# Cross-attention scores computed as keys by queries, with the softmax across partitions

## The diff under test

The scores are computed with the context rows on partitions: a fill is now two blocks of 128 context rows by 2 x 128 queries. ScalarE copies each block out of PSUM with the mask as its bias. VectorE takes the maximum over the 16 blocks, TensorE turns that 128x256 tile, VectorE reduces it to a row maximum and writes it on a diagonal, and TensorE spreads it over the partitions. VectorE subtracts it from the scores, ScalarE takes the exponential, GpSimd adds the blocks up, TensorE sums over partitions by a product with ones, and VectorE takes the reciprocal of 128x256. The probabilities are not turned any more, and their halves have a ring of 4 buffers in place of 3. A pair's first scores come before the pair's value fills, which stand between the scores and the value products. The mask is turned once for both batches.

```diff
+            def add_probs(h, groups):
+                for k in groups:
+                    pool.wait_ge(exp_done, CH * h + k + 1)
+                    for r in ((1,) if k == 0 else (2 * k, 2 * k + 1)):
+                        if r > 1:
+                            pool.wait_ge(sum_step, GR * h + r - 1)
+                        pool.tensor_tensor(a.acc[:, :], prob(0) if r == 1 else a.acc[:, :], prob(r), ALU.add).then_inc(sum_step, 1)
+                    if k == CH - 1:
+                        pool.wait_ge(sum_step, GR * h + GR - 1)
+                        pool.tensor_tensor(a.acc[:, 0:2 * SEQ], a.acc[:, 0:2 * SEQ], a.acc[:, 2 * SEQ:4 * SEQ],
+                                           ALU.add).then_inc(sum_step, 1)
...
+            def copy_scores(h, fills):
+                for u in fills:
+                    act.wait_ge(scores_filled, GR * h + u + 1)
+                    if h:
+                        act.wait_ge(pt_lo, GR * (h - 1) + u + 1)
+                        act.wait_ge(sum_step, GR * (h - 1) + max(u, 1))
+                    for q in range(2):
+                        i, at = 2 * u + q, slice(q * 2 * SEQ, (q + 1) * 2 * SEQ)
+                        n = h // KVH * SB + i
+                        ins = act.activation(prob(u)[:, at], A[u % 3][:, at], ACT.Identity, bias=a.mask_bias[:, n:n + 1])
+                    ins.then_inc(scores_copied, 1)
+            def copy_max(h):
+                act.wait_ge(norm_moved, MOVES * h + SPREAD)
+                act.activation(a.rb[:, :], A[0][:, 0:2 * SEQ], ACT.Copy).then_inc(mb_ready, 1)
+            def exp(h, k):
+                act.wait_ge(shifted, CH * h + k + 1)
+                act.activation(prob(2 * k, 2), prob(2 * k, 2), ACT.Exp, scale=SCALE).then_inc(exp_done, 1)
+            def hi_p(h, groups):
                 for r in groups:
...
+                    act.wait_ge(exp_done, CH * h + r // 2 + 1)
+                    if GR * h + r >= RING:
+                        act.wait_ge(pv_done, GR * h + r - RING + 1)
+                    act.activation(a.pt_hi[:, r % RING, :], prob(r), ACT.Copy).then_inc(pt_hi, 1)
...
+                hi_v(p, 6)
+                hi_wo(2 * first)
+                hi_v(p, 7)
+                hi_p(first, (4, 5))
+                hi_k(second, (0,))
+                hi_p(first, (6, 7))
+                hi_k(second, (1,))
+                hi_wv(after)
+                hi_k(second, (2, 3))
                 hi_wk(after)
-                hi_wv(after)
...
                 elif after < HEADS:
...
+                    hi_k(after, (0,))
+                    hi_wo(2 * first + 1)
+                    copy_max(second)
+                    exp(second, 0)
+                    hi_k(after, (1,))
+                    hi_p(second, (0, 1))
+                    exp(second, 1)
+                    hi_p(second, (2,))
+                    hi_k(after, (2,))
+                    hi_p(second, (3,))
+                    exp(second, 2)
+                    hi_p(second, (4, 5))
+                    exp(second, 3)
                     hi_k(after, (3,))
+                    hi_q(after)
+                    hi_p(second, (6, 7))
...
+            def find_max(h, ot_of=None):
+                for u in range(1, GR):
+                    dve.wait_ge(scores_copied, GR * h + u + 1)
+                    if u > 1:
+                        dve.wait_ge(max_step, GR * h + u - 1)
+                    elif h:
+                        dve.wait_ge(norm_moved, MOVES * (h - 1) + SUMMED)
+                    dve.tensor_tensor(a.acc[:, :], prob(0) if u == 1 else a.acc[:, :], prob(u), ALU.max).then_inc(max_step, 1)
+                    if u == 3 and ot_of is not None:
+                        lo_ot(ot_of)
+                dve.wait_ge(max_step, GR * h + GR - 1)
+                dve.tensor_tensor(a.acc[:, 0:2 * SEQ], a.acc[:, 0:2 * SEQ], a.acc[:, 2 * SEQ:4 * SEQ], ALU.max).then_inc(max_step, 1)
+            def row_max(h):
+                dve.wait_ge(norm_moved, MOVES * h + TURNED)
+                dve.tensor_reduce(a.rowmax[:, :], A[2][:, 0:2 * SEQ].rearrange("p (j s) -> p j s", j=2), AX.X,
+                                  ALU.max).then_inc(norm_made, 1)
+                dve.wait_ge(norm_made, MADES * h + ROWMAX)
                 for j in range(2):
...
+                    dve.tensor_scalar(a.rb[:, j * SEQ:(j + 1) * SEQ], t.ident[:, :], a.rowmax[:, j:j + 1],
+                                      None, ALU.mult).then_inc(norm_made, 1)
+            def shift(h, k):
+                dve.wait_ge(mb_ready, h + 1)
+                blocks = prob(2 * k, 2).rearrange("p (i s) -> p i s", i=4)
+                dve.tensor_tensor(blocks, blocks, bc(a.rb[:, :].rearrange("p (i s) -> p i s", i=1), 1, 4),
+                                  ALU.subtract).then_inc(shifted, 1)
             def inverse_sum(h):
...
+                dve.wait_ge(norm_moved, MOVES * h + SUMMED)
+                dve.reciprocal(a.rb[:, :], A[1][:, 0:2 * SEQ]).then_inc(norm_made, 1)
+            def lo_p(h, groups):
                 for r in groups:
                     dve.wait_ge(pt_hi, GR * h + r + 1)
...
+                    if GR * h + r >= RING:
+                        dve.wait_ge(pv_done, GR * h + r - RING + 1)
+                    dve.tensor_tensor(a.pt_lo[:, r % RING, :], prob(r), a.pt_hi[:, r % RING, :].bitcast(F32),
+                                      ALU.subtract).then_inc(pt_lo, 1)
             def scale_out(h):
...
+                dve.wait_ge(pv_done, GR * h + GR)
+                dve.wait_ge(norm_made, MADES * h + INVERSE)
+                b = h // KVH
+                dve.scalar_tensor_tensor(OT, PVB[:, 0:2 * SEQ], a.any_valid[:, b:b + 1], a.rb[:, :], ALU.mult,
+                                         ALU.mult).then_inc(ot_ready, 1)
...
+            def scores(h, fills):
+                for u in fills:
+                    if u == 0:
+                        pe.wait_ge(q_lo, h + 1)
+                    pe.wait_ge(k_lo, CH * h + (CH if h % KVH == 0 else u // 2 + 1))
+                    if u >= 3:
+                        pe.wait_ge(scores_copied, GR * h + u - 2)
+                    elif h:
+                        pe.wait_ge(norm_made, MADES * (h - 1) + INVERSE)
+                    for q in range(2):
+                        s = slice((2 * u + q) * P, (2 * u + q + 1) * P)
+                        mm = split3(pe, A[u % 3][:, q * 2 * SEQ:(q + 1) * 2 * SEQ],
+                                    [((a.k_hi[:, s], a.k_lo[:, s]),
+                                      (a.q_hi[:, :, :].rearrange("p j s -> p (j s)"), a.q_lo[:, :, :].rearrange("p j s -> p (j s)")))],
+                                    True, True)
+                    mm.then_inc(scores_filled, 1)
+            def turn_max(h):
+                pe.wait_ge(max_step, GR * h + GR)
                 for j in range(2):
...
+                    mm = pe.transpose(A[2][:, j * SEQ:(j + 1) * SEQ], a.acc[:, j * SEQ:(j + 1) * SEQ], t.ident[:, :])
+                mm.then_inc(norm_moved, 1)
+            def broadcast_max(h):
+                pe.wait_ge(norm_made, MADES * h + DIAG)
+                pe.matmul(A[0][:, 0:2 * SEQ], t.ones[:, :], a.rb[:, :], start=True, stop=True).then_inc(norm_moved, 1)
+            def broadcast_sum(h):
+                pe.wait_ge(sum_step, GR * h + GR)
+                pe.matmul(A[1][:, 0:2 * SEQ], t.ones[:, :], a.acc[:, 0:2 * SEQ], start=True, stop=True).then_inc(norm_moved, 1)
+            def weigh_values(h, groups):
                 ds = slice(h % 2 * HD, (h % 2 + 1) * HD)
...
+                for r in groups:
+                    if r == 0:
+                        pe.wait_ge(v_lo, FILLS * (h // 2 + 1))
+                        if h:
+                            pe.wait_ge(ot_lo, h)
                     pe.wait_ge(pt_lo, GR * h + r + 1)
                     pairs = []
                     for q in range(2):
                         i, at = 2 * r + q, slice(q * 2 * SEQ, (q + 1) * 2 * SEQ)
                         pairs.append(((values(i, 1, True)[:, 0, ds], values(i, 1, False)[:, 0, ds]),
...
+                                      (a.pt_hi[:, r % RING, at], a.pt_lo[:, r % RING, at])))
+                    split3(pe, PVB[:, 0:2 * SEQ], pairs, r == 0, r == GR - 1).then_inc(pv_done, 1)
...
+            turn_mask()
+            sum_valid()
             for p in range(PAIRS_OF_HEADS):
                 first, second, after = 2 * p, 2 * p + 1, 2 * p + 2
-                scores(first)
-                project_k(second, range(3))
-                weigh_values(first, between=lambda: project_k(second, (3,)), turning=after == KVH)
-                scores(second, between=lambda: project_out(first, 0))
+                scores(first, range(GR))
+                for f in range(FILLS):
+                    project_v(p, f)
+                    if f == 0:
+                        turn_max(first)
+                    if f == 1:
+                        broadcast_max(first)
+                    if f == 2 and p:
```

(275 more changed lines are left out.)

293 lines of the change are left out of this document (78 added, 215 removed).

## The computation

```python
q = (text_hidden @ Wq)...      # 16 query heads of 128
k = (vision_tokens @ Wk)...    # 8 key heads, each used by 2 query heads
v = (vision_tokens @ Wv)...
scores = jnp.einsum('bhtd,bhsd->bhts', q, k) / scale
scores = jnp.where(mask, scores, -jnp.inf)
attn = jnp.nan_to_num(jax.nn.softmax(scores, axis=-1), nan=0.0)
out = jnp.einsum('bhts,bhsd->bhtd', attn, v)
x = x + out.transpose(0, 2, 1, 3).reshape(B, T_text, N_HEADS * HEAD_DIM) @ Wo
```

## Baseline

| | |
|---|---|
| time, median of 3 runs | 2022.08 us (2021.75 to 2022.91) |
| the profiled execution: its own time, its span | 2023.75 us, 2021.8 us |
| mean granted TensorE clock | 0.985 |
| busy over the span: PE, VectorE, ScalarE, GpSimd | 96%, 62%, 44%, 43% |
| hi copy of a 128x512 fill out of PSUM (ScalarE, line 376) | 32 times, 600 ns |
| its lo remainder (VectorE, line 551) | 32 times, 692 ns |
| one reciprocal of 128x128 (VectorE, line 1346) | 953 ns |
| waits of TensorE in 100 to 690 us that name the context's DMA | 12.3 us in all, 5 times |
| waits of TensorE in the same stretch for the lo probabilities | 7.7 us in all, 16 times |

### One profiled run, no edit

One profiled execution on the slowest core, in us unless ns is written; L12 is line 12 of the kernel. 1 busy time (PEld: TensorE's weight loads), 2 busy tenths in 40 slices (PEclk: granted clock), 3 DMA queues, 4 the chain that ended last, 5 costly groups with the idle time before them and its releaser, 6 DMA issues. The chain is left out here.

```text
span 2021.8 us, 35206 instructions
## 1 busy us (share of the span) xinstructions
PE 1941.7 (96%) x13398; PEld 1789.4 (89%) x13398; DVE 1250.4 (62%) x2224; ACT 899.3 (44%) x1364; POOL 877.2 (43%) x448
## 2 busy tenths in 40 slices
PE   7999999789999996899999989999999999999998
PEld 6989889578989976899999888999999999999998
DVE  5353443445454466787887877666666666666664
ACT  4343443334343453555555544444444444444442
POOL 0111112011111222656555555666666666666664
PEclk9999999989999998999999989999999999999999
DMA  7311111211101123445488389999999999999990
GB/s 224 100 32 43 37 37 45 71 58 39 51 27 37 43 83 89 125 141 146 139 184 203 82 160 181 181 188 196 183 191 192 187 192 191 187 189 194 186 183 21
DMA packets 336309, 254.55 MB, mean 126 GB/s; under 512 B 52389, under 2 KB 327143, under 8 KB 336137
## 3 DMA queue, kind: packets, MB, share of 16 engines
q1 hardware_dynamic: 336136, 252.25, 59.9%
HBM read 251.14 MB, written 1.05 MB: 125 GB/s over the span
## 5 line engine op out<-in xcount | busy, mean ns | idle before, releaser
L1610 POOL TENSOR_TENSOR f_w_lo<-f_wt,f_w_hi 128x1024 fp32r<-128x1024 f32 x198 | 537.1, 2713 | 312.4 <-ACT f_w_hi L1606 308.3
L70 PE MATMUL bank<-t_xn_hi,f_w_hi 128*128 128x256 f32 (+1 forms) x2120 | 599.2, 283 | 7.6 <-DVE f_w_lo L1222 2.6
L71 PE MATMUL bank<-t_xn_lo,f_w_hi 128*128 128x256 f32 (+1 forms) x2120 | 595.8, 281 | 0.0
L72 PE MATMUL bank<-t_xn_hi,f_w_lo 128*128 128x256 f32 (+1 forms) x2120 | 595.6, 281 | 0.0
L70 PEld LDWEIGHTS bank<-t_xn_hi,f_w_hi 128*128 128x128 f32 (+1 forms) x2120 | 402.6, 190 | 14.5 <-issue 2.8
L71 PEld LDWEIGHTS bank<-t_xn_lo,f_w_hi 128*128 128x128 f32 (+1 forms) x2120 | 402.5, 190 | 5.1
L72 PEld LDWEIGHTS bank<-t_xn_hi,f_w_lo 128*128 128x128 f32 (+1 forms) x2120 | 402.1, 190 | 0.0
L1606 ACT ACTIVATE f_w_hi<-f_wt 128x1024 fp32r<-128x1024 f32 x297 | 314.0, 1057 | 81.0 <-DVE f_wt L1596 80.9
L1596 DVE STREAM_TRANSPOSE f_wt<-f_nat 128x512 f32<-128x512 f32 x396 | 245.7, 678 | 0.0
L1795 DVE TENSOR_TENSOR f_sgc<-bank,r_comb 128x256 f32<-128x256 f32 x99 | 42.0, 424 | 257.8 <-ACT bank L1711 253.3
L1711 ACT ACTIVATE bank<-bank 128x256 f32<-128x256 f32 x99 | 36.4, 368 | 336.8 <-PE bank L72 336.7
(11 more groups left out here) (304 smaller groups left out, 4160.7 us busy)
## 6 DMA issues: line engine op xcount, KB each, us to landing
f_nat<-in_L_ffn_w SPq DMA_DIRECT2D x352, 256.0 KB, 6.7
f_rows<-in_L_attn_in_proj_w SPq DMA_DIRECT2D x264, 128.0 KB, 2.9
m_nat_c<-in_L_attn_out_proj_w SPq DMA_DIRECT2D x32, 512.0 KB, 4.1
f_cols<-in_L_ffn_w SPq DMA_DIRECT2D x32, 512.0 KB, 11.4
f_rows<-in_L_ffn_w SPq DMA_DIRECT2D x32, 512.0 KB, 11.4
a_w_nat<-in_L_xattn_Wo SPq DMA_DIRECT2D x31, 512.0 KB, 3.7
f_cols<-in_L_ffn_w SPq DMA_DIRECT2D x32, 384.0 KB, 8.4
f_nat<-in_L_ffn_shared_w SPq DMA_DIRECT2D x44, 256.0 KB, 6.6
```

The costliest lines, as they stand in the source:

```text
L70: pe.matmul(out, sh, mh, start=first and i == 0, stop=False)
L71: pe.matmul(out, sh, ml, start=False, stop=False)
L72: mm = pe.matmul(out, sl, mh, start=False, stop=last and i == n - 1)
L1610: return eng.tensor_tensor(f.w_lo[:, at.par, w, :], f.wt[:, at.par, w, :], f.w_hi[:, at.par, w, :].bitcast(F32), ALU.subtract)
```

## Forecast, written ahead of the run

TensorE was taken as the limit, busy 49.45 of 50.00 us; 2022 less 44 us of net work saved plus 39 of new waits gave 2017, taken as 2012 us because some waits overlap, range 1988 to 2036.

## Measured

New time over old: 1.0379, so slower.

| | before | after |
|---|---|---|
| time, median | 2022.49 us (2021.75 to 2025.49, 4 runs) | 2099.95 us (2098.23 to 2100.54, 4 runs) |
| ratio, with its 95% interval | | 1.0379 [1.0361, 1.0397] |
| span of the profiled execution | 2021.8 us | 2098.8 us |
| mean granted clock | 0.985 | 0.966 |
| the mixer's normalized rows are turned (end of attention) | 765.2 us | 838.4 us |

The change made the kernel 77 us slower. Of the span's 77 us, 73 lie ahead of the mixer. The first fence holds busy time by engine (PE, PEld, DVE, ACT, POOL, then clock, DMA share, GB/s) of the kernel after in two stretches of 50 us, the counterpart of the earlier trace rows; the next two compare the attention from 100 us to its end, before and then after.

The account below looks back on a forecast made before the run.

Parts of the forecast that it names:

- 44 us of work saved net of what is added: TensorE in attention: 57 us from no longer turning probabilities, less 10 for transposes and broadcasts and about 3 for 256-column score products.
- 39 us of new waits: On TensorE's own path: bare value remainder, reciprocal, score copies and sum, together 4.9 us per pair over 8 pairs.
- 5 more for waits that overlap: Some new waits overlap one another, so the forecast was taken as 2012 us in place of 2017.
- TensorE is the limit, work taken off comes back: Where the change acts, TensorE is busy 49.45 of 50.00 us; work removed returns as time unless new waits take it.
- four waits that it priced: TensorE's waits for the values' copy and remainder, the reciprocal, ScalarE's score copies and the probability sum: 4.9 us per pair.
- The reciprocal of 128x256: Next head's scores wait for it: about 1.8 us, 0.7 hidden by the last value products, about 1 us per head.
- The values' remainder: Value products directly follow the values' projection, so the last copy (0.60) and remainder (0.69) stand bare: 1.3 us per pair.
- The second head's sum: GpSimd's serial chain of 7.5 additions, 9.7 us, ends about 1 us after TensorE asks in a pair's second head.
- ScalarE's copies of the scores: Two pieces of 0.386 us where a score fill takes 0.71: about 0.6 us of wait per pair.
- its strongest counter-case: Second head: VectorE's shifts and remainders wait for ScalarE and are slowed by GpSimd; 3 us more per pair, near 2036 us.
- The 5 us that were to come back from the second batch's context: Waits for that context shrink by perhaps 5 us through earlier loads; the last head's tail into the mixer costs about as much.

## Afterwards

### Why the prediction was wrong

The prediction said 2012 us; the time was 2099.95, 77 us over the 2022.49 us of the kernel before. It took TensorE as the limit, 44 us of work saved net of what is added, 39 us of new waits in its path, and no other cost.

The main cause of the measured loss is that VectorE and GpSimd block each other. The change took the probabilities out of PSUM, so that VectorE's remainder reads two SBUF operands, added shifts and maxima that do too, and gave GpSimd a chain of sums in SBUF. When such a VectorE operation meets a GpSimd operation, it stands still until that one is done: 128x512 remainders took 1203 ns on the mean where 687 were seen before (690 with no GpSimd operation beside them, 1428 with one), and TensorE waited for them. With the sums cut to 8 columns the kernel took 2056.66 us in place of 2099.95, with one of GpSimd's weight splits per pair cut to 8 columns 2082.78. Up to 7 us of the first gain are waits for the sum itself. The Trainium skill, SBUF — State Buffer, section "SBUF: two separate sides", says that VectorE and GpSimd share a pair of ports as "an exclusive lock, not a bandwidth split". A VectorE operation in a mode of two ports contends for it, and so does one with two SBUF inputs against a GpSimd operation that reads SBUF; whichever starts first holds it to its end. In which mode the diagonal writes ran, no run here shows. The trace agrees on the lock: two diagonal writes that began 0.07 us after a GpSimd operation of 2.34 us took 2.55 us for 0.57 us of work, while remainders with a PSUM operand took 0.68 us in the middle of the sums.

The 77 us add up from the estimates and rows: 36 us of work saved, 72 us more of idle TensorE in the attention, about 37 us lost to its lower clock, and 4 us behind the attention. The prediction had 44 saved, 39 of waits and nothing for the clock, and took off 5 more for waits that overlap.

Point by point:

- "TensorE is the limit, work taken off comes back": true only while nothing else is late. The work saved at the full clock came to about 36 us by the estimate from busy time and clock, not 44, and it showed in the time only once the waits were gone: with the sums and the split narrow, two score fills freed from the reciprocal and the order changed, the kernel took 2008.97 us. Why it was 36 and not 44 stays open.
- Of the four waits that it priced, three came as priced. The reciprocal of 128x256 took 1.75 us where 1.8 was estimated, and its waits were 14.7 us for 16. The values' remainder was bare for up to 1.4 us, 11.8 us in all for 10. The second head's sum cost 7.1 us for 8. The fourth did not show: no wait of TensorE names ScalarE's copies of the scores, for which the sum had 5 us. A wait that it did not price, for the output's remainder in the scores of the second head, cost 7.7 us; that remainder comes behind the first copies and maxima in its engines' order, so they may have a part in it. That the total, 41 us for 39, fits so well is partly luck. Freeing two score fills from the reciprocal gave 14.6 us.
- The step that failed is the price of VectorE's operations. It carried the 0.69 us of a remainder that reads PSUM over to one that reads SBUF on both sides, and put the contention with GpSimd only in its strongest counter-case, at 3 us a pair and 2036 us. The measured time lies 64 us above even that. The waits for the lo probabilities grew from 12.9 to 21.9 us and those for the diagonal from nothing to 16.3, which no term of the sum held.
- The second gap is TensorE's clock, which the sum had no term for. TensorE, with 103 us of idle time in the attention in place of 30.5, ran at the lower of its two levels (1.2 GHz) for 92 us in place of 17; if it was busy in all of that, this costs about 37 us, all that the change had saved. A wait therefore cost more than itself: in the run with the narrow weight split the waits for the diagonal fell by 12 us and the time by 17, and the lower level stood for 78 us.
- The 5 us that were to come back from the second batch's context did not: the waits that name its DMA fell from 12.3 to 8.5 us, those for its remainders rose from 2.8 to 7.0.
- Contention is the largest cause and not the whole. Taken off the 2099.95 us, the gains of the narrow sums (43 us) and the narrow split (17 us) leave 2040 us, an estimate by adding that is still over the kernel before. The waits that had been priced and the clock make up the rest.
- The profile before held a warning. In the mixer, a VectorE remainder of 128x1024 that reads SBUF alone (line 1222) ranged from 1214 to 2081 ns in its first seven executions, in a stage where GpSimd works on SBUF too. The one of 1214 ns had no GpSimd operation beside it, the other six had.

```profile
800.73 1.04 POOL L1062 TENSOR_TENSOR m_atri_lo<-t_tri,m_a_lo 128x512 fp32r<-128x512 f32 x1
800.77 2.08 DVE L1222 TENSOR_TENSOR f_w_lo<-f_wt,f_w_hi 128x1024 fp32r<-128x1024 f32 x1
```

Left open: how the clock's share and the order's share divide within the last 16 us of the 91 that the four changes together gave back, and what the kernel takes with the sum made in full on another engine, which was not tried.

### What to carry to other kernels

Before work is moved out of PSUM, look at who else uses SBUF: price a VectorE operation whose operands are all in SBUF by a row with GpSimd busy beside it, not by its PSUM sibling. Do not stop at a mean: 26 diagonal writes of 282 ns and six of 2355 look like 671 ns each, and the six alone cost TensorE 16 us. Keep long GpSimd operations away from the moments when a short VectorE operation stands between two TensorE steps; one split of 2.3 us per pair was worth 17 us here. When TensorE is 99% busy at full clock, a forecast needs a term for what new gaps do to its clock.

### What the runs showed of the hardware

- A VectorE operation with one PSUM operand kept its time beside GpSimd (684 to 689 ns), one with two SBUF operands did not (1203 ns on the mean, 790 with narrow sums, 690 with no GpSimd operation beside it), and GpSimd lost as well: its additions took 1698 ns on the mean, 1507 once VectorE's remainders read PSUM, and 1344 for each head's first.
- A VectorE operation with a single SBUF tensor operand (`tensor_scalar` of 128x128 with a scalar per partition) was blocked too: 2.55 us for two, against 0.57.
- A reciprocal of 128x256 out of PSUM took 1746 ns, where a product or remainder of that shape takes 416 to 492.
- In one place TensorE was busy for 2.60 of 5 us from 255 to 260 us, at a granted clock of 0.92; from 260 to 265 us the clock was 0.50.
